# Graph kernel on one core: chunk order of the second product, layer norm in pairs, row gather by column chunk, plain sums stacked under 96 rows

**Profile.** One profiled execution on the slowest core, in us unless ns is written; L12 is line 12 of the kernel. 1 busy time (PEld: TensorE's weight loads), 2 busy tenths in 40 slices (PEclk: granted clock), 3 DMA queues, 4 the chain that ended last, 5 costly groups with the idle time before them and its releaser, 6 DMA issues.

```text
span 194.6 us, 2330 instructions
## 1 busy us (share of the span) xinstructions
PE 160.3 (82%) x857; PEld 120.0 (62%) x857; DVE 87.3 (45%) x228; ACT 69.3 (36%) x133; POOL 25.9 (13%) x51
## 2 busy tenths in 40 slices
PE   0087888999999998839549989899999999999910
PEld 0065666777878877638336648456667768888800
DVE  2757938999994040403162567542346112021200
ACT  2794121112112247653877302324467232200110
POOL 2799000000030000000000416600000000000000
PEclk9999999999999999978996999999999999999985
DMA  5999999999900000100101204100000000000220
GB/s 165 286 381 387 379 388 386 387 385 387 284 0 0 0 3 2 54 0 1 53 3 44 64 3 140 65 3 0 0 0 3 0 0 0 0 3 0 108 108 7
DMA packets 14673, 21.79 MB, mean 112 GB/s; under 512 B 949, under 2 KB 5814, under 8 KB 14560
## 3 DMA queue, kind: packets, MB, share of 16 engines
q0 software_dynamic: 8832, 17.95, 32.4%
q1 hardware_dynamic: 5826, 3.65, 6.2%
HBM read 19.77 MB, written 2.10 MB: 112 GB/s over the span
## 4 chain that ended last, share of the span: by engine, by line
PE 54%; DMA 20%; ACT 8%; DVE 6%; POOL 4%; issue 3%; SPq 1%; POOLq 0%; DVEq 0%; ACTq 0%
DMA at_r<-adjT 15%; PE psB L1039 8%; PE psB L1040 7%; PE psA L1030 6%; PE psA L833 5%; PE psA L834 4%; POOL at_r L345 4%; DMA row_r<-adjT,index_sb 3%; ACT h_sb L688 3%; PE psB L804 3%; PE psB L805 2%; PE psA L1010 2%; PE psA L1009 2%; DMA x_sb<-x 2%; PE psB L996 2%
## 5 line engine op out<-in xcount | busy, mean ns | idle before, releaser
L804 PE MATMUL psB<-at_r,hi 128*128 128x512 f32 x64 | 28.0, 438 | 13.6 <-DMA at_r<-adjT 13.6
L455 DVE SCALAR_TENSOR_TENSOR odd<-at_r 128x2048 bf16<-128x2048 f32 x16 | 36.6, 2290 | 1.7 <-DVE odd L455 0.5
L833 PE MATMUL psA<-at_r,hi 128*128 128x512 f32 x64 | 26.7, 417 | 0.0
L805 PE MATMUL psB<-at_r,lo 128*128 128x512 f32 x64 | 25.8, 404 | 0.0
L834 PE MATMUL psA<-at_r,lo 128*128 128x512 f32 x64 | 25.5, 398 | 0.0
L1039 PE MATMUL psB<-at_r,y_hi 128*128 128x512 f32 x64 | 25.3, 396 | 0.0
L1040 PE MATMUL psB<-at_r,y_lo 128*128 128x512 f32 x64 | 24.9, 390 | 0.0
L804 PEld LDWEIGHTS psB<-at_r,hi 128*128 128x128 f32 x64 | 12.5, 196 | 19.6 <-DMA at_r<-adjT 16.8
L593 DVE SCALAR_TENSOR_TENSOR z_sb<-ub_sb,s_col,z_sb 128x512 f32<-128x512 f32 x12 | 9.1, 760 | 19.7 <-ACT z_sb L760 19.7
L760 ACT ACTIVATE z_sb<-psA,tiny_sb 128x512 f32<-128x512 f32 x12 | 8.2, 686 | 19.8 <-PE psA L1011 11.3
L805 PEld LDWEIGHTS psB<-at_r,lo 128*128 128x128 f32 x64 | 12.6, 197 | 2.8 <-issue 0.5
(11 more groups left out here) (175 smaller groups left out, 212.8 us busy)
## 6 DMA issues: line engine op xcount, KB each, us to landing
at_r<-adjT POOLq DMA_DIRECT2D x16, 1024.0 KB, 21.0
x_sb<-x SPq DMA_DIRECT2D x4, 256.0 KB, 3.6
outT<-out_sb SPq DMA_DIRECT2D x4, 256.0 KB, 2.5
rows<-xw_all SPq DMA_DIRECT2D x3, 256.0 KB, 2.3
rows<-xw_all SPq DMA_DIRECT2D x2, 128.0 KB, 2.3
plan_sb<-plan SPq DMA_DIRECT2D x1, 235.5 KB, 6.2
pattern_r<-pattern POOLq DMA_DIRECT2D x1, 192.0 KB, 36.2
w_sb<-W SPq DMA_DIRECT2D x1, 64.0 KB
```

What stands on the lines that cost most here:

```text
L455: dve.scalar_tensor_tensor(odd, tile, 0.5, tile, ALU.is_gt, ALU.not_equal, accum_out=b.odd_sb[:, u:u + 1]).then_inc(s_odd, 1)
L804: pe.matmul(bank(4 + c % 2), hi0[:, t, :], rhs, start=(t == 0), stop=False)
L805: mm = pe.matmul(bank(4 + c % 2), lo0[:, t, :], rhs, start=False, stop=(t == T - 1))
L833: pe.matmul(bank(c), hi1[:, t, :], rhs, start=(t == 0), stop=False)
```

**Timings so far.**

| what | value |
|---|---|
| time, median of 3 runs | 197.12 us (195.26 to 197.27) |
| profiled execution, its own time | 196.37 us |
| its span on the core | 194.6 us |
| TensorE matmul busy | 160.3 us (82%) |
| VectorE busy | 87.3 us (45%) |
| ScalarE busy | 69.3 us (36%) |
| GpSimd busy | 25.9 us (13%) |
| TensorE waiting for adjacency units | 13.6 us in 8 waits, the longest 10.6 us |

**Task.**

```python
def layernorm(x): return (x - mean(x, -1)) / sqrt(var(x, -1) + 1e-5)
# x: (2048, 128), adj: (2048, 2048) of 0 and 1, density 1/128
h  = relu(layernorm(x))
x1 = swish((adj @ h)  @ W0 + b)
x2 = swish((adj @ x1) @ W0 + b)
x  = x + x2
h  = relu(layernorm(x))
XW = h @ W1
s_col, s_row = XW @ a[:128], XW @ a[128:]
den = exp(leaky_relu(s_row[:, None] + s_col[None, :], 0.01))
num = adj @ den
att = where(num != 0, den / where(num != 0, num, 1), 0)
x = x + adj @ (att @ XW)
```

**Patch.** The adjacency loads begin earlier, and VectorE takes one of four first normalisations. The second product finishes its chunk 0 and chunk 2 earlier in the order; groups 0 and 1 go through residual, square root and normalisation as a pair, VectorE normalises most groups, and `score` and `turn` move. Row holders shrink from 128 to 96 (SPLIT goes from 0.36 to 0.385); they are ranked, read and gathered ahead of the column slots, in four gathers of one 512-column chunk each. The plain sums no longer enter each step by a matmul of their own: they are copied under the 96 gathered rows (partitions 96 to 127 of `row_r`), with their pattern in the same partitions of `d_hi`, so that the matmul with `d_hi` adds them. The sums of the outer nodes, `inject(2)`, the deep sums and the copy of the deep sums move to later places in the loop of steps, and the gather of XW block 0 behind the deep pieces on GpSimd. Buffer places and banks that only follow from this are left out.

```diff
-SPLIT = 0.36
+SPLIT = 0.385
...
-ROWS = 128
+ROWS = 96
...
@@ -351,24 +361,22 @@
             pool.wait_ge(s_ident, 1)
             pool.affine_select(out=ident, in_=ident, compare_op=ALU.not_equal, fill=1.0, base=0,
                                pattern=[[-1, P]], channel_multiplier=1).then_inc(s_const, 1)
+            load(0)
             pool.wait_ge(s_x[1], 16)
-            load(0)
-            pool.wait_ge(s_x[3], 16)
-            for u in range(1, T):
+            load(1)
+            pool.wait_ge(s_x[2], 16)
+            for u in range(2, T):
                 load(u)
-            pool.dma_start(pattern_r, pattern).then_inc(s_pat, 16)
+            pool.dma_start(d_hi[ROWS:P, :], pattern[ROWS:P, 0:NS]).then_inc(s_pat, 16)
+            pool.dma_start(pattern_r, pattern[:, NS:NS + P]).then_inc(s_pat, 16)
...
             pool.wait_ge(s_p1, C)
-            pool.memset(row_r.bitcast(FP32), 0.0).then_inc(s_zero, 1)
-            pool.wait_ge(s_lo1, C)
+            pool.memset(row_r[0:ROWS, :].bitcast(FP32), 0.0).then_inc(s_zero, 1)
 
             pair = lambda i: pq_bf[:, :, 0:12].rearrange("p t (d c) -> p t d c", d=2)[:, :, :, 2 * i:2 * i + 2]
             twice = lambda ap: ap.unsqueeze(2).to_broadcast([P, T, 2, 2])
-            pool.wait_ge(s_ub, 2)
-            pool.memset(xw_sb, 0.0).then_inc(s_zero, 1)
-            pool.memset(d_hi[:, 0:OPEN].bitcast(FP32), 0.0).then_inc(s_zero, 1)
-            pool.memset(d_lo[:, 0:OPEN].bitcast(FP32), 0.0).then_inc(s_zero, 1)
             pool.wait_ge(s_clear, 2)
...
+            pool.wait_ge(s_ub, 2)
+            pool.memset(xw_sb, 0.0).then_inc(s_zero, 1)
+            pool.memset(d_lo.bitcast(FP32), 0.0).then_inc(s_zero, 1)
             pool.wait_ge(s_offc, 1)
             pool.wait_ge(s_local, 1)
             pool.tensor_tensor(key_sb, flag_sb, off_sb[:, 0:3].unsqueeze(2).to_broadcast([P, 3, T]),
                                ALU.mult).then_inc(s_key, 1)
             pool.wait_ge(s_key, 1)
+            pool.tensor_tensor(pay_sb[:, 1, 0, :], key_sb[:, 2, :], local_sb[:, 2, :], ALU.add).then_inc(s_key, 1)
             pool.tensor_tensor(key_sb[:, 0:2, :], key_sb[:, 0:2, :], local_sb[:, 0:2, :], ALU.add).then_inc(s_key, 1)
-            pool.tensor_tensor(pay_sb[:, 1, 0, :], key_sb[:, 2, :], local_sb[:, 2, :], ALU.add).then_inc(s_key, 1)
-            pool.wait_ge(s_key, 2)
+            pool.wait_ge(s_key, 3)
             pool.tensor_tensor(pay_sb[:, 0, 0, :], key_sb[:, 0, :], key_sb[:, 1, :], ALU.add).then_inc(s_key, 1)
...
-            gather = lambda dst, src, i: pool.indirect_dma_start(
-                dst, None, src, bass.IndirectOffsetOnAxis(ap=index_sb[:, i:i + 1], axis=0),
-                bounds_check=N - 1, oob_is_err=False)
-            pool.wait_ge(s_idx, 1)
+            parts = adjT.rearrange("n (c m) -> (n c) m", c=C)
+
+            def gather_rows(c):
+                pool.indirect_dma_start(
+                    row_r[0:ROWS, c * CH:(c + 1) * CH], None, parts,
+                    bass.IndirectOffsetOnAxis(ap=indexr_sb[0:ROWS, c:c + 1], axis=0),
+                    bounds_check=N * C - 1, oob_is_err=False).then_inc(s_gat[c], 16)
+
+            def gather_xw(k):
+                pool.indirect_dma_start(
+                    xw_sb[:, k, :], None, rows_d,
+                    bass.IndirectOffsetOnAxis(ap=index_sb[:, k:k + 1], axis=0),
+                    bounds_check=N - 1, oob_is_err=False).then_inc(s_gx[k], 16)
+
             pool.wait_ge(s_zero, 4)
-            gather(row_r, adjT, BLOCKS).then_inc(s_gat, 16)
+            pool.wait_ge(s_idxr, 1)
+            gather_rows(0)
             for g in range(G):
                 pool.wait_ge(s_rows[g], 16)
-            for k in (1, 2, 0):
-                gather(xw_sb[:, k, :], rows_d, k).then_inc(s_gx[k], 16)
+            pool.wait_ge(s_idx, 1)
+            gather_xw(1)
+            gather_rows(1)
+            gather_xw(2)
 
             deep = lambda i: pd_bf[:, :, 0:3 * DEEP].rearrange("p t (s i) -> p t s i", i=3)[:, :, :, i]
             pool.wait_ge(s_m, 1)
@@ -412,6 +436,9 @@
                 pool.tensor_tensor(m_sb, m_sb, deep(i), ALU.subtract).then_inc(s_deepstep, 1)
             pool.wait_ge(s_deepstep, 4)
             pool.tensor_copy(deep(2), m_sb).then_inc(s_pd3, 1)
+            gather_xw(0)
+            gather_rows(2)
+            gather_rows(3)
...
-                dve.tensor_tensor(lo0[:, part(c)], h0_sb[:, part(c)], hi0[:, part(c)].bitcast(FP32),
-                                  ALU.subtract).then_inc(s_lo0, 1)
+                dve.scalar_tensor_tensor(lo0[:, part(c)], h0_sb[:, part(c)], 0.0, hi0[:, part(c)].bitcast(FP32),
+                                         ALU.max, ALU.subtract).then_inc(s_lo0, 1)
+
+            def normalise(dst, t):
+                return dve.tensor_scalar(dst, x_sb[:, t, :], mean[:, t:t + 1], rstd[:, t:t + 1],
+                                         ALU.subtract, ALU.mult)
+
+            def first_norm(c):
+                scales(c, part(c))
+                t = (c + 1) * Q - 1
+                normalise(h0_sb[:, t, :], t).then_inc(s_norm0, 1)
...
+            def first_statistics(c):
                 dve.wait_ge(s_x[c], 16)
                 statistics(tiles(c))
-                if c > 0:
-                    scales(c - 1, part(c - 1))
-                if c > 1:
-                    first_low(c - 2)
-            scales(C - 1, part(C - 1))
-            first_low(C - 2)
-            first_low(C - 1)
+
+            first_statistics(0)
+            first_statistics(1)
+            first_norm(0)
+            first_statistics(2)
+            first_norm(1)
+            first_low(0)
+            first_statistics(3)
+            first_norm(2)
+            first_low(1)
+            first_norm(3)
+            first_low(2)
+            first_low(3)
...
-            for g in range(3):
-                residual(g)
+            def second_norm(g):
                 scales(C + g, group(g))
-                if g < 2:
-                    take_scores(g)
+                if g >= 2:
+                    dve.wait_ge(s_tr, g - 1)
+                for i, t in enumerate(members(g)):
+                    done = normalise(h1_sb[g % 2][:, i, :], t)
+                done.then_inc(s_norm, 1)
+
+            residual(0)
+            residual(1)
+            second_norm(0)
+            second_norm(1)
+            take_scores(0)
+            residual(2)
+            take_scores(1)
+            second_norm(2)
+            take_scores(2)
             residual(3)
             residual(4)
-            take_scores(2)
             scales(C + 3, group(3))
-            scales(C + 4, group(4))
-            for t in members(4):
-                done = dve.tensor_scalar(h1_sb[0][:, t % 2, :], x_sb[:, t, :], mean[:, t:t + 1], rstd[:, t:t + 1],
-                                         ALU.subtract, ALU.mult)
-            done.then_inc(s_normd, 1)
+            second_norm(4)
             take_scores(3)
             take_scores(4)
...
-            ranges = ((slice(FIRST, OPEN), slice(FIRST, OPEN)), (slice(OPEN, NS), slice(OPEN, NS)),
-                      (slice(0, ROWS), slice(NS, NS + ROWS)))
-            for i, (src, dst) in enumerate(ranges):
-                done = dve.tensor_scalar(below_hi[:, dst], iota[:, src], off_sb[:, 3 + i:4 + i], None, ALU.is_le)
-            chain.step(done)
-            for i, (src, dst) in enumerate(ranges):
-                done = dve.scalar_tensor_tensor(hot_sb[:, dst], iota[:, src], off_sb[:, i:i + 1], below_hi[:, dst],
+
+            def mark(cls, src, dst):
+                return dve.scalar_tensor_tensor(hot_sb[:, dst], iota[:, src], off_sb[:, cls:cls + 1], below_hi[:, dst],
                                                 ALU.is_gt, ALU.mult)
-            dve.memset(hot_sb[:, 0:FIRST], 0.0).then_inc(s_hot, 1)
+
+            def bound(cls, src, dst):
+                return dve.tensor_scalar(below_hi[:, dst], iota[:, src], off_sb[:, 3 + cls:4 + cls], None, ALU.is_le)
+
+            at_deep, at_shallow = (slice(FIRST, OPEN),) * 2, (slice(OPEN, NS),) * 2
+            at_row = slice(0, ROWS), slice(NS, NS + ROWS)
+            chain.step(bound(2, *at_row))
+            mark(2, *at_row).then_inc(s_hotr, 1)
+            bound(0, *at_deep)
+            chain.step(bound(1, *at_shallow))
+            mark(0, *at_deep)
+            dve.memset(hot_sb[:, 0:FIRST], 0.0)
+            mark(1, *at_shallow).then_inc(s_hot, 1)
+
+            lead = slice(0, ROWS)
+            dve.wait_ge(s_gotr, 1)
+            chain.step(dve.tensor_copy(gotr_sb[lead].rearrange("p v t -> p (v t)"), gotr))
+            chain.step(dve.tensor_tensor(samer_sb[lead], gotr_sb[lead, 0, :],
+                                         plan_sb[lead, SLOTID][:, BLOCKS:BLOCKS + 1].to_broadcast([ROWS, T]), ALU.is_equal))
+            chain.step(dve.tensor_tensor(prodr_sb[lead], gotr_sb[lead, 1:3, :],
+                                         samer_sb[lead].unsqueeze(1).to_broadcast([ROWS, 2, T]), ALU.mult))
```

(284 more changed lines are left out.)

32 lines of the change are left out of this document (12 added, 20 removed).

**Estimate beforehand.** TensorE was taken to bound the kernel; gains 5 + 1 + 4 + 4 less losses 2.4, 0.9 and 2 gave 8.7 us, or 188.4 us, stated as 188, between 182.5 and 193; faster by over 1% had 0.89.

**After the run.** New time over old: 0.9281, so faster.

The changed kernel took 182.48 us (median of 4 runs, 181.31 to 183.02) against 197.18 us before: a ratio of 0.9281 with a 95% interval of 0.9243 to 0.9319. The profiled execution took 183.02 us with a span of 181.1 us, against 196.37 us and 194.6 us.

The account below looks back on a forecast made before the run.

Parts of the forecast that it names:

- the new order: Between second product and scores: TensorE's waits for normalised (4.7 us) and swished tiles (4.3 us) mostly go; 5 us gained.
- the steps: Twelve steps each lose their pattern matmul, 0.47 us for the first: about 5 us, counted as 4 us gained.
- the earlier loads: At the kernel's start: adjacency loads that begin earlier gain 1 us.
- ScalarE would set the pace: In the twelve steps: ScalarE's logarithm and exponential come close to TensorE's limit, so 4 us counted instead of about 5.
- The losses in the loop: In the loop of steps: outer sums 2.4 us, injection of chunk 2 0.9 us, stall after the deep sums 2 us.
- The outer sums: Hidden before, now in the loop; only about 1 us of them covers a wait, so 2.4 us lost.
- The injection of chunk 2: Moves into the loop of steps and costs some 0.9 us.
- The copies of the deep sums: Next step needs this copy, on ScalarE and VectorE behind the late gather of XW block 0: 2 us stall.
- What the forecast feared most: Late row and XW gathers on GpSimd's queue hold up several steps, TensorE's clock falls, gains are used up: 199 us.
- The gather: Last scores to first step: rows found first, in a quarter of the bytes, land some 5 us sooner; 4 us gained.
- the copies that stack the plain sums end last: Before the first step: with rows sooner, slots' exponentials, split and stacking on ScalarE end last; gain estimated at 4 us.

**Why the prediction was right, and which terms were off.**

The forecast was 188 us, faster, from a sum of gains of 8.7 us; 182.48 us came, a gain of 14.7 us. The direction was right, and the part that gave most was named among the terms. But the time lies on the very edge of the range of 182.5 to 193 us, so the range held only just: two gains (the new order and the steps) were sized too small, and one (the earlier loads) did not come.

**The main cause is the new order between the second product and the ranks**: chunk order, layer norm in pairs, and the places of the scores, the injections and the row broadcasts. With that part alone put back to the old order the kernel took 193.25 us, 11.3 us more than the changed kernel and only 2.8 us less than the kernel before. Before, TensorE waited 4.7 us for normalised tiles and 4.3 us for swished ones; after, the waits there are 1.5 us for swished tiles and about 1.5 us of smaller ones. Between the matmuls that transpose the first group back and those that need its normalised tiles stand now five blocks of the second product (each eight 128 x 512 matmuls of 0.23 us), where the old order had two. Within this part, the injections and row broadcasts are worth 3.6 us and the pairing 1.9 us when only they are put back; the chunk order was not put back alone, so its share is not shown.

**This term was forecast at 5 us and was worth 6.4 us up to the scores and 2.4 us behind them.** The forecast counted the waits and left out two things. First, the injections and row broadcasts now fill the waits for the last two groups, and are out of the way of the ranks' chain behind the scores: with only these put back behind the scores the kernel took 185.71 us, 3.6 us more. Second, the clock. In the kernel before, the granted clock was 0.72 in 84 to 90 us and 0.76 in 104 to 108, after idle gaps; in the changed kernel it is 1.00 from 84 to 104, and the last eight score matmuls took 1.15 us instead of 1.93. The Trainium skill (TensorE: Matmul & The Clock Gate, What's actually happening) states that the engine's clock is set by how busy it has been, at one of two levels, 1.2 and 2.4 GHz. The traces agree: in the run with the old order the eight matmuls of the first injection took 1.71 us after the gap, and the equal eight of the second 0.89 us. The pairing itself is the lesser part: with groups 0 and 1 taken singly the kernel took 184.0 us, 1.9 us more.

**The twelve steps gave 6.9 us, where 4 us were forecast.** The forecast took off the removed pattern matmul's own time, about 5 us in twelve steps, and cut that to 4 us for fear that ScalarE would set the pace. But the removed matmul had 32 rows among matmuls of 128, and the next one's weights could not load under it: the sums of a step fell from 0.42 + 0.43 + 0.23 us to 0.23 + 0.23, by 0.62 us. From the first step's sums to the end of the last product (the stretch, its length, TensorE's busy time, and so on; before, then after):

```profile
123.30:185.74 62.44, 61.75 (x344) 45.70 (x344) 17.24 (x42) 19.82 (x42) 2.15 (x5) 1.00 0.03 11
112.33:172.54 60.21, 59.32 (x373) 46.13 (x371) 18.68 (x49) 21.77 (x45) 7.23 (x9) 1.00 0.07 21
```

TensorE's work fell by 2.4 us although 3.58 us of outer sums and 0.89 us of an injection came in, so the steps' sums became 6.9 us shorter. With a 32-row matmul put back into every step the kernel took 188.19 us, 6.2 us more; with a 128-row one in its place 184.34 us, 2.4 us more. ScalarE did not eat it up: TensorE idled for 0.9 us of the stretch, and for 0.7 us before. The Trainium skill (TensorE: Matmul & The Clock Gate, Why this matters for your kernels) states that a single matmul with 32 rows takes the same time as one with 128. The traces agree for a matmul behind one of its own kind, 0.23 us for 128 rows behind 128 and for 32 behind 32; where the row count changes, it is 0.42 to 0.43 us.

**The losses in the loop were forecast at 5.3 us and came to about 4.9 us, in other shares.** The outer sums take 3.58 us, and the wait that they cover was 0.34 us and not the 1 us that the forecast counted, since the third step's sums stood in the rest of it:

```profile
126.95 1.13 PE L1030 MATMUL psA<-xw_sb,z_sb 128*128 128x128 f32 x8 [0.34 <-ACT z_sb L773]
```

So they cost 3.2 us instead of 2.4. The injection of chunk 2 takes 0.89 us, as forecast. The copies of the deep sums take 1.40 us (123.89 to 125.29), but two matmuls of the next step run beside them, and TensorE waits 0.8 us, where 2 us were forecast. With 6.9 us gained this leaves 2.0 us of gain by the pieces, against 2.2 us measured from the first step to the end of the last product, where the forecast had a loss of 1.3 us. What the forecast feared most, late gathers on GpSimd's queue that hold up several steps, did not come: in this stretch TensorE waited for no gather, and its granted clock was 1.00.

**The gather was forecast well in size.** From the last scores to the first step 4 us were forecast and 5.0 came, but 2.4 of these lie ahead of the offsets and belong to the new order. Behind the offsets 2.6 us came; in three runs whose clock did not fall there (with a 32-row or a 128-row matmul more in each step, and with groups 0 and 1 taken singly) it is 3.5 us, 8.3 us from the offsets to the first step against 11.8 before. There the copies that stack the plain sums end last, as forecast: TensorE waits 0.8 us for them. But the chunks have a share in it: with one gather of whole rows, started at the same time, the kernel took 184.88 us, 2.9 us more, because it landed after 6.1 us instead of 3.0 to 3.5.

**The earlier adjacency loads gained nothing, where 1 us was forecast.** TensorE made its first matmul at 10.81 us instead of 10.58, and at 11.0 to 11.8 in the six other kernels with these loads. In the changed kernel it was released by VectorE's first low part instead of by the adjacency: x arrived later beside the first unit (4.8 us median to landing instead of 3.6), and that low part, which now stands behind the statistics of the third quarter of x, started at 10.0 instead of 8.8 us. 50 us later the kernel was 0.5 us behind, the others 0.1 to 1.2 us. No run changed the loads alone, so what they did and what the new order on VectorE did is not told apart.

Put back singly, the new order, the 32-row matmul and the whole gather cost 11.3 + 6.2 + 2.9 = 20.4 us. Less the 4.9 us of losses in the loop and the 0.5 us at the start this is 15.0 us, close to the 14.7 us that all gained together. Each of these costs is good to little more than 1 us, and the whole gather of 96 rows is not the gather of 128 that the kernel had before, so some of the agreement may be luck.

**What to carry to other kernels.**

Idle gaps of TensorE cost twice where its clock falls behind them, so look for independent work that is due later (here injections and broadcasts) and put it into the gap: it fills the wait, holds the clock, and is out of the way of the next chain. A small matmul with fewer rows between full ones is dearer than its own line shows; look at the line behind it, and where partitions are free, stack its operands under those of a full matmul. Before a longer gather is called free, compare its landing with the time at which its reader is ready otherwise, in a profile whose clock did not fall there. When work is moved under a wait, take the wait from the engine's own idle time and not from the chain, in which the engine may have been busy with something else.

**What the runs showed of the hardware that was not expected.**

- In these traces, a change between 32-row and 128-row matmuls keeps the next weights from loading under the running matmul: 0.43 us of the chain instead of 0.23, in both directions, and 0.23 for the second of two 32-row ones.
- The time of an indirect gather of 96 rows depended on the bytes: 3.0 to 3.5 us for rows of 2 KB, 6.1 us for rows of 8 KB. Bytes are not all of it: 128 rows of 8 KB took 5.65 us in the kernel before.
- With a 1 MB load issued at 1.9 us instead of 4.8, beside the loads of x, these took 4.6 to 5.2 us to landing (medians of seven profiles) instead of 3.6 in the one profile of before, and nothing was won. No run changed this alone.
